# Expert weights split ahead of time in the second attention, experts unrolled in the same program

## The diff under test

All weights of all experts lie in one input of 8 x 128 x 4096 values, read in 64 chunks of 512 columns. From step 6 of the second attention on, every second step has VectorE reduce one chunk to its largest magnitude; at steps 134 to 139 the scales of all experts are made; from step 143 on, every second step has VectorE scale a chunk in place, ScalarE copy it to the high half, GpSimd subtract to get the low half, and a transfer store both to a tensor in DRAM. The experts' code follows in the same block, without a loop and without the two blocks; two experts' halves are resident, and an expert's halves are loaded when the expert two before it is done. The token numbers of all experts are loaded once, in three transfers. The last group's results are finished and scattered in two parts. The stores and loads of the sync engine in the attention are placed by steps. Matmul shapes, group widths and their order in the experts are as before. Some buffers move: the linear layer's weights into the arena, the halved chunks over the low halves of the queries.

```diff
+CHUNK, CHUNKS = 512, 8
+PEAK_STEP, PEAKS_STEP, REDUCE_STEP, SCALE_STEP, HALF_STEP = 6, 134, 135, 139, 144
+EXPERT = E * CHUNKS
...
+def chunk_of(t, first, steps):
+
+    m, rest = divmod(t - first, steps)
+    return m if rest == 0 and 0 <= m < EXPERT else None
...
+def load_chunk(nc, g, a, s, sp, m, turn):
+
+    n = turn * EXPERT + m
+    if turn == 0:
+        wait(sp, s.peaked, m - 1)
+    elif m < 2:
+        sp.wait_ge(s.peaked, EXPERT)
+    else:
+        sp.wait_ge(s.w_low, m - 1)
+    e, k = divmod(m, CHUNKS)
+    sp.dma_start(g.f_raw[:, n % 2], a["weights"][e, :, k * CHUNK:(k + 1) * CHUNK]).then_inc(s.raw[n % 2], 16)
...
+def split_sync(nc, g, a, s, sp, t):
+    m = chunk_of(t, PEAK_STEP + 1, 2)
+    if m is not None and m + 2 < EXPERT:
+        load_chunk(nc, g, a, s, sp, m + 2, 0)
...
+    m = chunk_of(t, HALF_STEP + 2, 2)
+    if m is not None:
+        e, k = divmod(m, CHUNKS)
+        which, at = k // 4, k % 4 * CHUNK
+        sp.wait_ge(s.w_low, m + 1)
+        sp.dma_start(g.split[e].rearrange("p (w s x) -> p w s x", w=2, s=2)[:, which, :, at:at + CHUNK],
+                     g.f_half[m % 4]).then_inc(s.halved[m % 4], 16)
+        if m + 2 < EXPERT:
+            load_chunk(nc, g, a, s, sp, m + 2, 1)
...
+def split_vector(nc, g, s, dve, t):
+    v = nc.vector
+    m = chunk_of(t, PEAK_STEP, 2)
+    if m is not None:
+        dve.wait_ge(s.raw[m % 2], (m // 2 + 1) * 16)
+        v.tensor_reduce(g.f_peak[:, m:m + 1], g.f_raw[:, m % 2], axis=AX.X, op=ALU.max, apply_absolute_value=True)\
+            .then_inc(s.peaked, 1)
...
+    m = chunk_of(t, HALF_STEP - 1, 2)
+    if m is not None:
+        e, k = divmod(m, CHUNKS)
+        at = k // 4 * E + e
+        dve.wait_ge(s.raw[m % 2], (EXPERT // 2 + m // 2 + 1) * 16)
+        v.tensor_scalar(g.f_raw[:, m % 2], g.f_raw[:, m % 2], g.f_sc[:, at:at + 1], None, ALU.mult)\
+            .then_inc(s.w_sc, 1)
...
+def split_scalar(nc, g, s, act, z, t):
+    m = chunk_of(t, HALF_STEP, 2)
+    if m is None:
+        return
+    act.wait_ge(s.w_sc, m + 1)
+    if m == 0:
+        act.wait_ge(s.ck_made, z.J + NB // 2)
+    wait(act, s.halved[m % 4], m // 4 * 16)
+    nc.scalar.activation(g.f_half[m % 4][:, 0], g.f_raw[:, m % 2], ACT.Copy).then_inc(s.w_high, 1)
...
+def split_pool(nc, g, s, pool, t):
...
+    m = chunk_of(t, HALF_STEP + 1, 2)
+    if m is not None:
+        pool.wait_ge(s.w_high, m + 1)
+        pool.tensor_tensor(g.f_half[m % 4][:, 1], g.f_raw[:, m % 2], g.f_half[m % 4][:, 0], ALU.subtract)\
+            .then_inc(s.w_low, 1)
...
+RESIDENT = 2
...
+def ex_sync(nc, g, a, s, sp):
+    sp.wait_ge(s.tab, B * (16 * (SUB * NQB + 1)))
+    load_ids(nc, g, s, sp, 0, 0, TILES[0])
+    load_ids(nc, g, s, sp, 1, TILES[0], GT)
+    load_ids(nc, g, s, sp, 2, GT, E * GT)
+    sp.dma_start(g.b2[:], a["L0_ffn_b2"].rearrange("(a e) d -> a e d", a=1).to_broadcast((P, E, D))).then_inc(s.b2_in, 16)
+    for e in range(RESIDENT, E):
+        sp.wait_ge(s.l2, (e - 1) * NG * FC)
+        load_weights(nc, g, s, sp, e)
...
         else:
             for t in range(3, STEPS):
                 att_vector(nc, g, s, dve, z, t)
+                split_vector(nc, g, s, dve, t)
+    ex_vector(nc, g, s, dve)
...
-    def rounds(engine, group):
-
-        group(0, 0)
-        with engine.Fori(0, ROUNDS - 1) as ep:
-            for i in range(1, PG):
-                group(ep, i)
-            group(ep + 1, 0)
-        for i in range(1, PG):
-            group(ROUNDS - 1, i)
...
-                    if q is not None and (i % NG, f) == (0, FC - 1):
-                        dve.wait_ge(s.f_w, q * 64 + 64)
-                        expert_largest(nc, g, dve, 1 - half, 0)
...
-    first_expert(nc, g, a, f)
-    experts(nc, g, a, f)
```

More of the change, by code:

```diff
@@ L974, in store_pair, with att_sync @@
         .then_inc(s.r_out, 16)
[L977 to L986, removed]
+def att_sync(nc, g, a, s, sp, z, t):
+    n = closed(t, 3)
+    if n is not None and n < NQB:
+        at = (n - 1) * QB + 1
+        sp.wait_ge(s.o, z.K + 2 * n + 1)
+        if n == 0:
+            sp.dma_start(a["out"][z.b, 0:1, :], g.row[0:1, 0, D:2 * D]).then_inc(s.o_out, 16)
+            for k in range(2):
+                sp.wait_ge(s.h_out[k], (z.b + 1) * (NQB // 2) * 16)
+        else:
+            sp.dma_start(a["out"][z.b, at:at + QB, :].rearrange("(t p) d -> p t d", p=P), g.row[:, :, D:2 * D])\
+                .then_inc(s.o_out, 16)
+        sp.dma_start(g.hb[:], g.h_res[z.b, n * QB:(n + 1) * QB, :].rearrange("(t p) d -> p t d", p=P))\
+            .then_inc(s.h_in, 16)
+    n = closed(t, 14)
+    if n is not None and n < NQB:
+        at = z.b * N + (n - 1) * QB + 1
+        sp.wait_ge(s.routed, z.N + n + 1)
+        if n == 0:
+            sp.dma_start(g.rows[z.b * N:z.b * N + 1, :], g.row[0:1, 0]).then_inc(s.r_out, 16)
+        else:
+            sp.dma_start(g.rows[at:at + QB, :].rearrange("(t p) d -> p t d", p=P), g.row[:]).then_inc(s.r_out, 16)
 def att_pool(nc, g, s, pool, z, t):
@@ new lines, in split_sync_first @@
+def split_sync_first(nc, g, a, s, sp):
+    sp.wait_ge(s.upper, B * NQB)
+    sp.wait_ge(s.h_made, B * NQB)
+    for m in range(2):
+        load_chunk(nc, g, a, s, sp, m, 0)
+    sp.dma_start(g.f_b1[:], a["biases"].rearrange("p (e f) -> p e f", f=FC)).then_inc(s.b1_in, 16)
+def split_sync(nc, g, a, s, sp, t):
+    m = chunk_of(t, PEAK_STEP + 1, 2)
+    if m is not None and m + 2 < EXPERT:
+        load_chunk(nc, g, a, s, sp, m + 2, 0)
+    if t == PEAKS_STEP:
+        for m in range(2):
+            load_chunk(nc, g, a, s, sp, m, 1)
+    m = chunk_of(t, HALF_STEP + 2, 2)
[7 more added lines that the diff above has]
+            load_chunk(nc, g, a, s, sp, m + 2, 1)
@@ new lines, in split_vector @@
+def split_vector(nc, g, s, dve, t):
[5 more added lines that the diff above has]
+            .then_inc(s.peaked, 1)
+    if t == PEAKS_STEP:
+        dve.drain()
+        for which in range(2):
+            v.tensor_reduce(g.f_mx[:, which * E:(which + 1) * E],
+                            g.f_peak[:].rearrange("p (e w k) -> p e w k", w=2, k=CHUNKS // 2)[:, :, which],
+                            axis=AX.X, op=ALU.max)
+        dve.wait_ge(s.b1_in, 16)
+        v.tensor_reduce(g.f_mx[:, 2 * E:3 * E], g.f_b1[:], axis=AX.X, op=ALU.max, apply_absolute_value=True)
+        dve.drain().then_inc(s.w_max, 1)
+    if t == SCALE_STEP:
+        m, sc, isc = g.f_mx, g.f_sc, g.f_isc
+        dve.wait_ge(s.w_red, 1)
+        v.scalar_tensor_tensor(out=m[:, 2 * E:], in0=m[:, 0:E], scalar=float(D), in1=m[:, 2 * E:], op0=ALU.mult, op1=ALU.add)
+        dve.drain()
+        scale_of(nc, dve, sc[:], isc[:], m[:])
+        v.tensor_tensor(g.f_in[:], sc[:, 2 * E:], isc[:, 0:E], ALU.mult)
+        v.tensor_tensor(g.f_out[:], isc[:, 2 * E:], isc[:, E:2 * E], ALU.mult)
+        v.tensor_tensor(g.f_b1[:], g.f_b1[:], sc[:, 2 * E:].unsqueeze(2).to_broadcast((P, E, FC)), ALU.mult)
+        dve.drain()
+        v.tensor_scalar(g.f_in[:], g.f_in[:], 1.0 / A_SCALE, None, ALU.mult)
+        dve.drain()
+    m = chunk_of(t, HALF_STEP - 1, 2)
[5 more added lines that the diff above has]
+            .then_inc(s.w_sc, 1)
@@ new lines, in split_scalar @@
+def split_scalar(nc, g, s, act, z, t):
[8 more added lines that the diff above has]
+def split_pool(nc, g, s, pool, t):
+    if t == REDUCE_STEP:
+        pool.wait_ge(s.w_max, 1)
+        pool.partition_all_reduce(g.f_mx[:], g.f_mx[:], P, bass.bass_isa.ReduceOp.max).then_inc(s.w_red, 1)
+    m = chunk_of(t, HALF_STEP + 1, 2)
[3 more added lines that the diff above has]
+            .then_inc(s.w_low, 1)
@@ new lines, with width, tiles, ids_at @@
+FIRST = CAP // P // 3 * P
+GROUPS = ((0, FIRST), (FIRST, QB), (FIRST + QB, CAP - FIRST - QB))
+assert GROUPS[-1][1] <= QB
+NG = len(GROUPS)
+TILES = tuple(-(-w // P) for _, w in GROUPS)
+ALL = E * NG
+RESIDENT = 2
+def width(n):
+    return GROUPS[n % NG][1]
+def tiles(n):
+    return TILES[n % NG]
+def ids_at(n, t):
+    at = n // NG * GT + GROUPS[n % NG][0] // P + t
+    return slice(at, at + 1)
+def rows_of(n, t):
+    return min(P, width(n) - t * P)
+def gathered(n):
+    return (n // 3 + 1) * 16 * tiles(n)
@@ new lines, in scattered, with load_weights, load_ids, ex_sync_first @@
+def scattered(n):
+    return 16 * sum(tiles(m) for m in range(n % 2, n + 1, 2))
+def load_weights(nc, g, s, sp, e):
+    sp.dma_start(g.w_half[:, e % RESIDENT], g.split[e]).then_inc(s.w_in[e % RESIDENT], 16)
+def load_ids(nc, g, s, sp, k, first, end):
+    with nc.allow_non_contiguous_dma(reason="token numbers onto the partitions"):
+        sp.dma_start(g.ids[:, first:end], g.table[first * P:end * P, 0].rearrange("(t p) -> p t", p=P))\
+            .then_inc(s.ids[k], 16)
+def ex_sync_first(nc, g, a, s, sp, z):
+    for k in range(4):
+        sp.wait_ge(s.halved[k], EXPERT // 4 * 16)
+    sp.wait_ge(s.ck_made, z.J + NB)
+    for e in range(RESIDENT):
+        load_weights(nc, g, s, sp, e)
@@ new lines, in ex_sync, with ex_pool, gather, scatter @@
+def ex_sync(nc, g, a, s, sp):
```

(209 more changed lines are left out.)

285 lines of the change are left out of this document (13 added, 272 removed).

## The computation

```python
B, N, D, E, F = 2, 4097, 256, 8, 1024       # two images of 64 x 64 tokens and a class token
h = tokenizer(x)                            # depthwise 3 x 3 convolution and a linear layer
h = h + attention(layernorm(h))             # one head of width 256
x = layernorm(h).reshape(T, D)
idx, prb = argmax(softmax(x @ gate_w + gate_b))
C = ceil(1.25 * T / E)                      # 1281 places for each expert
buf[idx, pos] = x                           # pos: place in the expert's queue, dropped if pos >= C
hmid = relu(einsum('ecd,edf->ecf', buf, w1) + b1)
y = einsum('ecf,efd->ecd', hmid, w2) + b2
h = h + nan_to_num(y[idx, pos] * prb * kept)
```

## Where the time went without the edit

| what | before |
| --- | --- |
| time, median of 3 (lowest, highest) | 2521.26 us (2517.06, 2521.91) |
| profiled execution, its span | 2517.9 us, 2516.2 us |
| granted TensorE clock, mean | 0.951 |
| TensorE busy | 2268.0 us, 90% |
| VectorE busy | 1752.5 us, 70% |
| ScalarE busy | 1419.6 us, 56% |
| GpSimd busy | 996.6 us, 40% |
| data moved by DMA | 103.22 MB |

### One profiled run, no edit

One profiled execution on the slowest core, in us unless ns is written; L12 is line 12 of the kernel. 1 busy time (PEld: TensorE's weight loads), 2 busy tenths in 40 slices (PEclk: granted clock), 3 DMA queues, 4 the chain that ended last, 5 costly groups with the idle time before them and its releaser, 6 DMA issues. The chain is left out here.

```text
span 2516.2 us, 49528 instructions
## 1 busy us (share of the span) xinstructions
PE 2268.0 (90%) x18732; PEld 1822.3 (72%) x18732; DVE 1752.5 (70%) x3397; ACT 1419.6 (56%) x2467; POOL 996.6 (40%) x963
## 2 busy tenths in 40 slices
PE   6979999999999986989999999999964888988886
PEld 3548888888888864568888888888752655655554
DVE  6865767777686767846686776777643777777775
ACT  3444666666666663445666666666643555554553
POOL 1121445444454451112454454544442344344432
PEclk8989999999999987989999999999986999999998
DMA  3000010010010022000010011001023222333410
GB/s 106 26 26 10 2 35 18 18 35 18 19 35 18 25 69 75 26 17 10 1 35 18 18 35 34 19 18 35 18 76 84 78 66 74 97 95 92 103 33 22
DMA packets 85468, 103.22 MB, mean 41 GB/s; under 512 B 28429, under 2 KB 63510, under 8 KB 85228
## 3 DMA queue, kind: packets, MB, share of 16 engines
q1 hardware_dynamic: 71708, 69.65, 9.6%
q0 software_dynamic: 13376, 30.34, 4.4%
q10 hardware_dynamic: 144, 0.02, 0.0%
HBM read 59.14 MB, written 45.21 MB: 41 GB/s over the span
## 5 line engine op out<-in xcount | busy, mean ns | idle before, releaser
L686 PE MATMUL ps<-arena 128*128 128x256 f16 (+4 forms) x3136 | 895.1, 285 | 68.7 <-DVE arena L1896 36.1
L687 PE MATMUL ps<-arena 128*128 128x256 f16 (+4 forms) x3136 | 894.6, 285 | 0.0
L688 PE MATMUL ps<-arena 128*128 128x256 f16 (+4 forms) x3136 | 894.4, 285 | 0.0
L994 POOL TENSOR_TENSOR arena<-arena 128x512 f16<-128x512 f32 x512 | 558.0, 1093 | 694.0 <-ACT arena L1037 685.9
L1026 ACT ACTIVATE arena<-ps 128x512 f32<-128x512 f32 x512 | 305.5, 597 | 505.1 <-PE ps L688 500.4
L1223 PE MATMUL ps<-arena 128*128 128x257 f16 x2048 | 563.2, 275 | 11.1 <-ACTq L716 11.1
L1225 PE MATMUL ps<-arena 128*128 128x257 f16 x2048 | 560.1, 273 | 0.0
L1224 PE MATMUL ps<-arena 128*128 128x256 f16 x2048 | 559.7, 273 | 0.0
L1088 DVE TENSOR_TENSOR arena<-ps,arena 128x512 f32<-128x512 f32 x480 | 330.4, 688 | 287.5 <-ACT arena L1026 285.7
L686 PEld LDWEIGHTS ps<-arena 128*128 128x128 f16 (+1 forms) x3136 | 308.1, 98 | 172.7 <-issue 58.6
L1031 ACT ACTIVATE arena<-arena,score 128x512 f32<-128x512 f32 x512 | 365.3, 714 | 3.5 <-DVE arena L1076 3.2
(11 more groups left out here) (264 smaller groups left out, 2588.8 us busy)
## 6 DMA issues: line engine op xcount, KB each, us to landing
token_rows<-arena SPq DMA_DIRECT2D x16, 1026.0 KB
arena<-in_L_ffn_w SPq DMA_DIRECT2D x16, 1024.0 KB, 12.8
arena<-in_xT SPq DMA_DIRECT2D x16, 512.0 KB, 4.4
residual_rows<-arena SPq DMA_DIRECT2D x16, 512.0 KB, 2.9
arena<-residual_rows SPq DMA_DIRECT2D x16, 512.0 KB, 4.4
out_tokens<-arena SPq DMA_DIRECT2D x16, 512.0 KB
arena<-token_rows,arena POOLq DMA_INDIRECT x88, 3.9
out_tokens<-arena POOLq DMA_INDIRECT x88, 2.6
```

Source lines behind the costliest of these rows:

```text
L686: nc.tensor.matmul(out, x_hi, y_hi, start=start and i == 0, stop=False)
L687: nc.tensor.matmul(out, x_hi, y_lo, start=False, stop=False)
L688: last = nc.tensor.matmul(out, x_lo, y_hi, start=False, stop=stop and i == len(parts) - 1)
L994: pool.tensor_tensor(g.pl[:, v % RING], kept(g, v), g.ph[:, v % RING], ALU.subtract).then_inc(s.p_lo2, 1)
```

## On the chip

Run time went up by 0.52%.

The change made the kernel slower: 2532.2 us, median of 20 runs (2522.46 to 2542.03), against 2519.35 us before, median of 20 (2514.9 to 2527.79). The ratio is 1.0052, 95% interval 1.0042 to 1.0063. The profiled execution after is one of the slower ones, 2542.03 us with a span of 2540.3 us; I compare its stretches with those of the profiled execution before (span 2516.2 us), and the totals by the medians, which are 12.9 us apart where these two executions are 24.1 us apart.

The account below looks back on a forecast made before the run. TensorE was taken as the limit in the second attention, idling some 13 us per 100 in the experts; 17 + 19 + 18 + 10 + 3 - 3 = 64 us off 2521 gave 2457 us, range 2420 to 2490.

Parts of the forecast that it names:

- VectorE would rise from 75% to some 86%: Second attention: the added chunk reductions, later scalings, raise VectorE's busy share from 75% to some 86%.
- cost 3 us: Second attention: added work every second step over 64 chunks twice; TensorE works two steps ahead, so 3 us lost.
- its mean would be 67%: Second attention: GpSimd's busy share rises from 48% to 67% with subtractions near 1.0 us each.
- The way to slower that I named: In-order queues: if the added 0.57, 0.4 and 0.54 us are not hidden, 97 us lost, 2554 us; slower 0.07.
- The sizes: Second attention, per chunk: reduction 0.57 us, scaling 0.4, ScalarE copy near 0.54, GpSimd subtraction near 1.0; step about 2.6 us.
- The start of the experts: Between last router arithmetic and first expert: barriers, reductions, scales and split go, 20 to 23 us remain; 17 us saved.
- 19 + 18 + 10 + 3 = 50 us: Experts: GpSimd subtraction wait 19, half of VectorE subtraction wait 18, higher clock 10, split last group 3 us saved.
- TensorE's 19.0 us of waits: Experts: TensorE's wait for GpSimd's weight subtraction, 19.0 us, goes whole.
- given half, 18 us: Experts: of 36.1 us waits ending at VectorE's subtraction, half may go, 18 us; finishing of results stays.
- given the clock 10 us: Experts: a fuller TensorE should hold a higher clock, saving 10 us over 580 us.
- the split last group: Experts: splitting the last group gives 3 us.

## Looking back

### Why the prediction was wrong

**The main cause.** The change made the kernel slower by 0.5% because the weights' preparation lost 89.6 us in the second attention, 76.1 of them where the weights are halved, more than the 65.5 us that it won in the experts and ahead of them (all in the profiled executions, 24.1 us apart where the medians are 12.9). More than half of the halving's loss is a collision. Once in 32 steps come the router rows, the table scatter and the closing of a block, in which VectorE was busy 20.03 of 22.9 us before anything was added. VectorE's scaling and GpSimd's subtraction fell into these steps as into all others, and the stretch grew to 32.5 us. With the same work moved out of these steps, four buffers given, the stretch took 22.6 us again, the halving lost 32.3 instead of 76.1 us, and the kernel took 2494.36 us, 1.0% less than before the change. With four buffers and the work left where it was, the halving lost 69.3 us and the kernel took 2533.73 us, so the place of the work made the difference. The other 32.3 us are what the added work costs even in its better place.

**Step by step.**

- I said that VectorE would rise from 75% to some 86% in the attention, that TensorE works two steps ahead, and that this would cost 3 us. This is the step that failed: the attention lost 89.6 us (2.6 before step 8, 10.9 in the reductions, 76.1 in the halving). The 75% was a mean over stretches at 87% and 68%, and 0.48 us every second step brings the first to its limit: 4 x 0.48 us on 20.03 of 22.9 us. The slack of two steps holds for the scores; TensorE's wait for a block's shift has one step, and it was 28.5 us in the halving stage.
- I took the added work of GpSimd for harmless, since its mean would be 67%. It was not full, yet with its subtraction left out the kernel took 2507.36 us, 24.8 us less than after the change, as much as with VectorE's scaling left out (2507.94 us, 24.3 less); with both left out it took 2481.32 us, 50.9 less. It acted in part through VectorE: a pair of VectorE's operations that takes 0.9 us took 6.60 us until GpSimd's run of five operations had ended, and 4.5 us with the subtraction left out. In part it acted directly: TensorE waited 14.9 us for GpSimd's own work of the attention in the halving, not at all before the change, and 8.9 us with the subtraction left out.
- I did not price the reduction over the partitions for all experts at once. It held GpSimd's queue for 13.6 us, and the 8 steps around it took 33 us for 22.7 in every kernel that had it.
- The way to slower that I named, 97 us lost if the additions are not hidden, was near the 89.6 us measured in the attention; I gave slower a chance of 0.07. That nearness is luck in part, for its mechanism was too plain: the additions nearly hide in the quiet steps (6 us a period with all 16 chunks there) and cost more than their length in the full ones.
- The sizes: the reduction of a chunk took 0.68 us, not 0.57, the scaling 0.48, not 0.4 (for which I had named no row), ScalarE's copy 0.62, not 0.54, GpSimd's subtraction 1.09, not 1.0. The measured sizes are 9 to 20% above mine, which changes little. A step takes 2.8 us (89.6 us for 32), not 2.6, which changes little too.
- The start of the experts: 17 us forecast, 17.9 us measured. TensorE waits 21.1 us for its first transpose, where it waited 39.3 us before.
- The experts: 19 + 18 + 10 + 3 = 50 us forecast, 47.6 us measured, and the sum is near by luck. TensorE's 19.0 us of waits for GpSimd's weight subtraction went whole, as I said. Its 36.1 us behind VectorE's subtraction went whole too, where I had given half, 18 us. Its busy time fell by 13.1 us for the same 3440 matmuls (503.7 to 490.7 us), where I had given the clock 10 us. What the split last group gave was not measured apart. Against these stands a new wait: six times in the experts TensorE waits for gathered rows, 53.4 us in all less the first 21.1 us. The waits from 1973 us on:

```profile
PE ps L1619 <- DMA arena<-token_rows,arena: 53.4, 7, 21.1
```

So the experts could be up to some 32 us faster still; a gather waits until the results of an earlier group are finished. That is read from the trace alone; no run tried it.

**What did not matter.** The largest new wait, ScalarE's 73.3 us for VectorE's scaling, vanished with four buffers and two steps of slack, and the kernel took 2533.73 us where it took 2532.2 us. Leaving out 62 of the 64 chunk loads of the halving gave 2528.86 us. A long wait on an engine that is not the limit shows where a loss ends up, not where it comes from.

**What stays open.** In the kernel with the chunks moved, 32.3 us of the halving's loss remain: some 10 us around the reduction over the partitions, and about 6 us in each period, of which the copies and transfers alone carry 2 to 4. How the collision divides into VectorE's own work, the time GpSimd holds it, and TensorE's direct waits for GpSimd wasn't measured apart. By the medians the two removals add up (24.3 + 24.8 us alone, 50.9 us together); by the halving in single executions they overlap (36.2 + 33.5 us alone, 58.5 us together), and such executions of the kernel after differ by up to 20 us, so neither is shown.

### What to carry to other kernels

Before work is put in the background of a stage, cut the stage into its shortest repeating stretches and read the busy share of each engine in the fullest one, not the mean: room of 25% on average was 13% where it counted. Then place the work by stretch; moving the same operations out of 10 of 32 steps, with four buffers for two, turned a loss of 0.5% into a gain of 1.0%. And judge a wait by taking it away, for the largest new one here was worth almost nothing.

### What the runs showed of the hardware

- In every router pass of the halving a VectorE operation lasted until a whole run of back-to-back GpSimd operations had ended. In three of the four it was an operation with two inputs in SBUF: 6.60 us for a pair of 0.87 us, ending 0.3 us after the run. A small one with a single input in SBUF did the same, in the fourth pass and, on a shorter run, before the change. Before the change, in VectorE's timeline:

```profile
1582.45 0.69 DVE L1076 TENSOR_TENSOR arena<-arena,ps 128x512 f32<-128x512 f32 x1
1583.06 0.68 DVE L1088 TENSOR_TENSOR arena<-ps,arena 128x512 f32<-128x512 f32 x1
...
1583.98 1.64 DVE L762 TENSOR_SCALAR var<-mv 128x2 f32<-128x2 f32 x1
```

In GpSimd's:

```profile
1582.38 3.20 POOL L994 TENSOR_TENSOR arena<-arena 128x512 f16<-128x512 f32 x3
```

  The small one ends at 1585.62 us, the run at 1585.58 us. The two large ones ahead of it, with one input in SBUF and one in PSUM (ps), ran inside the same GpSimd run at their usual 0.69 us. After the change the small one's line, L765 there, took up to 4.79 us for 128x2 elements.
- A reduction over the partitions of 128x24 values is 0.43 us busy in the profile, and GpSimd's queue did nothing else for 13.6 us around it, with no wait in the profile to account for the rest.
- After the stalls TensorE's granted clock was 0.93 over 76.4 us, where it was 1.00 over the same 24 steps before the change. Of the 76.1 us lost in the halving, 56.5 us are TensorE's idle time (79.9 us after, 23.4 before) and 19.6 us are busy time at the lower clock, 403.8 for 384.3 us over the same 3579 matmuls.
